# An adapter, MLP and attention kernel: both stages put into one block, the first sample's attention entry inside the MLP

## The chip, the cores and the metric

The kernel runs on one core of one Trainium2 chip. The metric is the device time of one execution in microseconds; each version is run several times and the median counts. All other times here come from one profiled execution, in microseconds from the first instruction of its span.

The engines are TensorE (PE, with PEld for its weight loads), VectorE (DVE), ScalarE (ACT), GpSimd (POOL) and SyncE (SP), whose queue issues most of the transfers. Each engine works through its own instructions in order; semaphores tie the engines together.

## The reference

The input is 8 samples of 512 tokens with 256 features, and one condition vector of 64 numbers per sample. Four steps follow each other, cut here to what matters:

```
# L0: adapter whose weights are made from the condition
Wd_b, Wu_b = Wd + 0.1*(c @ Wdd.T + bdd), Wu + 0.1*(c @ Wdu.T + bdu)
x = x + relu(x @ Wd_b.T + bd) @ Wu_b.T + bu                     # 256 -> 128 -> 256
# L1: gated MLP, its hidden activations and down weights quantised
h = x * (c @ norm_w.T + 1) * rsqrt(mean(x*x) + eps)
val, gate = split(h @ up_w.T)                                    # 256 -> 2 x 1024
x = x + act_quant(val * gelu(gate)) @ weight_quant(down_w).T
# L2: layer norm with a conditioned bias
x = (layernorm(x) * w + b + tanh(c @ lin_w.T + lin_b)) * w + b
# L3: transformer block, 16 heads of 16
x = x + a_alpha * attention(ada_rmsnorm(x)) 
x = x + f_alpha * swiglu(ada_rmsnorm(x))                         # 256 -> 1024 -> 256
```

## The kernel before, in words

All float32 products are made of three matmuls, with a high and a low part of each operand (`matmul3`, L73): high by high, high by low, low by high. So each activation that feeds a matmul is first rounded (the high part, on ScalarE or VectorE) and then subtracted (the low part, on VectorE or POOL). Weights are split in the same way.

There are two blocks of code, one after the other, and every engine ends the first before any begins the second.

**The first block**, `adapter_and_mlp` (L152), makes the adapter's weights from the condition (until about 80 us), and then runs `body(b)` for samples b = 0 to 7. A body has eight steps, u = 0 to 7. Step u does the up projection of token tile u // 2 (128 tokens), half u % 2: six matmuls of 512 columns for the gate and six for the value (`up`, L361), into the four banks of the two score pairs. ScalarE does gelu, VectorE the product. Between the steps stand, on TensorE, the transposes of the quantised activations and the down projection of the tile before (`quant_transposes`, L375, `down`, L383), and the adapter and the norm transposes of sample b + 1 (`adapter_down`, `adapter_up`, `norm_transposes`), which use the two fill banks F1 and F0. Tiles 2 and 3 of a sample are quantised and projected down in the body of the next one. VectorE finds each tile's largest value (`find_scales`, L754), adds the result to the residual with its statistics (`add_mlp`, L767), and centres the sample before (`centre`, L781). POOL does the low parts and the layer norm's product and sum (`condition`, L994). The transformer's eight half pieces of weights pass through the tile `xt` one a sample, and are split there by ScalarE (`split_weights`, L568) and POOL (`rest_weights`, L978). In sample 7 the first attention sample is normalised, transposed and modulated as an extra sample `NB`; its q and k are projected after the last body (`project_qk`, L393), among the last two tiles' down projections (L493 to L500):

```
            for b in range(NB):
                body(b)
            project_qk(0)
            quant_transposes(LAST, 2)
            project_qk(1)
            down(LAST, 2)
```

**The second block**, `transformer` (L1050), first sets ones, loads the q/k stacks of sample 0 from a scratch in DRAM, projects v (`project_v`, L1292), and computes 12 lead scores (L1455), with their row maxima on VectorE (`find_max`, L1653). Then it runs `body(b)` for b = 0 to 8, of 32 steps each. In step s of sample b, TensorE makes a pair of transposed scores (`scores_t`, L1317), which ScalarE turns into exp (`exp`, L1523), and the scores 12 steps ahead (`scores`, L1298); every second step it weighs the values (`weigh_values`, L1330). At fixed steps stand the entry of sample b + 1 (`entry_transposes`, `project_qk` at steps 7 to 10, `project_v` at 11 and 12) and the leave of sample b - 1 (output projection, norm, SwiGLU feed-forward). Body 0 has no leave part. The exp needs each row's maximum as a row of the q stack; SyncE brings it there (`store_max`, L1192). There is one score pair for the transposed scores, one for the others, and a bank T for small transposes.

The order of work on every engine is written out by hand in these bodies: an instruction that waits holds up all that stands behind it on its engine.

## Time and profile before

| | us |
|---|---|
| runs before (3) | 1172.84 to 1174.67, median 1174.3 |
| the profiled execution | 1170.97 |
| its span, first to last instruction | 1169.2 |
| TensorE busy | 1078.8 (92%), mean granted clock 0.958 |
| VectorE, ScalarE, POOL busy | 722.4 (62%), 637.7 (55%), 364.5 (31%) |

The span is 1.8 us shorter than its execution's own time; the rest lies around it. Busy time of TensorE is the time in which a matmul is under way; a busy TensorE is not one at its peak. The granted clock is the share of full speed (2.4 GHz) that it had; 0.5 is the lower of its two levels, 1.2 GHz, and numbers between are means. In a timeline row the bracket at the end tells how long the engine was idle before, and what it waited for.

### The profile page before, as it was taken

Reading aid. Unit: us, or ns where it says so; the run is one execution under the profiler, and the core shown is the slowest. Engines: PE = TensorE matmul, PEld = TensorE weight load, DVE = VectorE, ACT = ScalarE, POOL = GpSimd, SP = SyncE. Lnnn points to the kernel's source line nnn. Section 1 sums busy time; section 2 is a strip of 40 time slices with the busy share of each in tenths; the row PEclk is TensorE's granted clock in tenths of the full one; section 3 lists DMA queues with packets and bytes.
Section 4 is the critical chain, followed back from the end, with each engine's and each line's share of the span. In section 5 each row is a group of like instructions: output and inputs, shape, how many; then the busy total and the mean of one; then the engine's idle time right before and its main releaser. Section 6 shows DMA issues by size and latency. Waiting matters only on the chain.

```text
span 1169.2 us, 18665 instructions
## 1 busy us (share of the span) xinstructions
PE 1078.8 (92%) x6950; PEld 729.9 (62%) x6950; DVE 722.4 (62%) x1083; ACT 637.7 (55%) x994; POOL 364.5 (31%) x299
## 2 busy tenths in 40 slices
PE   6649999999984888999999999999999999989978
PEld 2127888888762333676566566666666666646768
DVE  1357876666767667656766665676665676665242
ACT  0316677777861466646655565564664664555431
POOL 0024566555620001322422331421332242223233
PEclk9759999999995899999999999999999999999989
DMA  9971111111013131221222121131122122100000
GB/s 341 411 207 55 54 55 55 44 48 37 18 56 108 64 110 36 97 68 28 83 58 62 55 83 37 38 127 37 38 99 65 29 82 67 53 10 2 10 10 19
DMA packets 48969, 86.37 MB, mean 74 GB/s; under 512 B 9072, under 2 KB 21232, under 8 KB 46640
## 3 DMA queue, kind: packets, MB, share of 16 engines
q1 hardware_dynamic: 44400, 80.99, 21.0%
q10 hardware_dynamic: 4480, 4.20, 1.4%
q8 instruction: 56, 0.92, 0.3%
q14 instruction: 33, 0.27, 0.1%
HBM read 61.82 MB, written 23.07 MB: 73 GB/s over the span
## 4 chain that ended last, share of the span: by engine, by line
PE 61%; DVE 3%; ACT 2%; issue 2%; POOL 1%; SPq 0%; DMA 0%; POOLq 0%; ACTq 0%; DVEq 0%
PE bank L75 12%; PE bank L1337 11%; PE bank L76 10%; PE bank L77 10%; PE score_pair L1325 8%; PE score_pair L1306 5%; DVE maxes L1659 2%; PE bank L1345 1%; ACT probs L1528 1%; PE bank L1263 1%; PE bank L1374 1%; PE bank L1354 1%; DVE act_t_lo L1690 1%; PE bank L1314 1%; SPq L1188 0%
## 5 line engine op out<-in xcount | busy, mean ns | idle before, releaser
L1659 DVE TENSOR_REDUCE maxes<-score_pair 128x2 f32<-128x1024 f32 x256 | 312.8, 1225 | 215.9 <-PE score_pair L1306 215.0
L1528 ACT ACTIVATE probs<-score_pair 128x1024 f32<-128x1024 f32 x256 | 261.6, 1022 | 220.9 <-PE score_pair L1325 220.7
L1811 POOL TENSOR_TENSOR hid_lo<-full_c,hid_hi 128x512 fp32r<-128x512 f32 x64 | 83.3, 1302 | 266.9 <-ACT hid_hi L1558 266.9
L75 PE MATMUL bank<-act_t_hi,wt_hi 128*128 128x256 f32 (+1 forms) x520 | 160.2, 308 | 1.4 <-DVE act_t_hi L1636 1.4
L76 PE MATMUL bank<-act_t_lo,wt_hi 128*128 128x256 f32 (+1 forms) x520 | 148.4, 285 | 0.0
L77 PE MATMUL bank<-act_t_hi,wt_lo 128*128 128x256 f32 (+1 forms) x520 | 148.1, 285 | 0.0
L1325 PE MATMUL score_pair<-stack_q,stack_k 49*128 49x512 f32 x512 | 128.7, 499 | 14.2 <-ACT probs L1528 11.8
L1337 PE MATMUL bank<-probs,v 128*32 128x512 f32 x1024 | 139.0, 615 | 0.3 <-issue 0.2
L75 PEld LDWEIGHTS bank<-act_t_hi,wt_hi 128*128 128x128 f32 x520 | 99.6, 192 | 60.0 <-issue 57.2
L1306 PE MATMUL score_pair<-stack_k,stack_q 48*128 48x512 f32 x512 | 111.3, 431 | 8.4 <-DVE maxes L1659 4.2
L75 PE MATMUL score_pair<-up_hi,h_hi 128*128 128x512 f32 x256 | 105.0, 410 | 2.2 <-POOL h_lo L938 2.2
L77 PE MATMUL score_pair<-up_hi,h_lo 128*128 128x512 f32 x256 | 101.0, 394 | 0.0
L76 PE MATMUL score_pair<-up_lo,h_hi 128*128 128x512 f32 x256 | 100.9, 394 | 0.0
L77 PEld LDWEIGHTS bank<-act_t_hi,wt_lo 128*128 128x128 f32 x520 | 99.7, 192 | 0.3
L76 PEld LDWEIGHTS bank<-act_t_lo,wt_hi 128*128 128x128 f32 x520 | 99.7, 192 | 0.2
L75 PE MATMUL bank<-wt_hi,hid_hi 128*128 128x256 f32 x312 | 93.9, 301 | 0.0
L1325 PEld LDWEIGHTS score_pair<-stack_q,stack_k 49*128 49x128 f32 x512 | 48.4, 185 | 70.1 <-ACT probs L1528 22.5
L76 PE MATMUL bank<-wt_lo,hid_hi 128*128 128x256 f32 x312 | 88.1, 282 | 0.0
L77 PE MATMUL bank<-wt_hi,hid_lo 128*128 128x256 f32 x312 | 87.9, 282 | 0.0
L1823 POOL TENSOR_TENSOR xres<-xn_c,xres 128x512 f32<-128x512 f32 x32 | 41.0, 1283 | 143.6 <-DVE xn_c L1706 143.6
L1552 ACT ACTIVATE xn_c<-bank 128x512 f32<-128x512 f32 x64 | 38.1, 596 | 85.4 <-PE bank L77 69.6
L750 DVE SCALAR_TENSOR_TENSOR act_out<-score_pair,rms,gelu 128x512 f32<-128x512 f32 x64 | 48.0, 750 | 55.9 <-ACT gelu L546 42.3
(176 smaller groups left out, 1980.7 us busy)
## 6 DMA issues: line engine op xcount, KB each, us to landing
qk_scratch<-split SPq DMA_DIRECT2D x28, 512.0 KB, 2.7
stack_q<-qk_scratch SPq DMA_DIRECT2D x192, 64.0 KB, 2.2
stack_k<-qk_scratch SPq DMA_DIRECT2D x192, 64.0 KB, 2.2
stage<-wdd_t SPq DMA_DIRECT2D x8, 1024.0 KB, 8.7
stage<-wdu_t SPq DMA_DIRECT2D x8, 1024.0 KB, 11.5
xt<-x_t SPq DMA_DIRECT2D x8, 512.0 KB, 3.9
xres<-x SPq DMA_DIRECT2D x8, 512.0 KB, 4.9
xt<-pieces SPq DMA_DIRECT2D x8, 512.0 KB, 3.3
```

The source lines that it names most:

```text
L75: pe.matmul(out, left[0], right[0], start=start, stop=False)
L76: pe.matmul(out, left[0], right[1], start=False, stop=False)
L77: return pe.matmul(out, left[1], right[0], start=False, stop=stop)
L750: dve.scalar_tensor_tensor(act_out[:, t % 2, g * 512:(g + 1) * 512], bank[2 * g][:, :], rms[:, b % 2, t:t + 1], gelu[:, g, :], ALU.mult, A ...
L1306: last = pe.matmul(banks[i % len(banks)][:, a, :], stack_q[r:r + 3 * DH, p, t * P:(t + 1) * P], stack_k[r:r + 3 * DH, p, :], start=True, s ...
L1325: last = pe.matmul(ST[:, a, :], stack_k[r:r + 3 * DH + 1, p, t * P:(t + 1) * P], stack_q[r:r + 3 * DH + 1, p, :], start=True, stop=True)
L1337: last = pe.matmul(PV[32 * j:32 * j + 32, :], v[:, t, VW * h:VW * h + 32], probs[:, t % 2, j, :], start=t == 0, stop=t == TT - 1)
L1528: act.activation(probs[:, t % 2, 2 * jj:2 * jj + 2, :], ST[:, :, :], ACT.Exp, scale=DH ** -0.5).then_inc(exp_ready, 1)
L1552: act.activation(gate, M[half][:, :], ACT.Tanh, scale=0.5).then_inc(tanh_ready, 1)
L1659: dve.tensor_reduce(out[:, :, 4 * jj + t], banks[i % len(banks)][:, :, :], axis=AX.X, op=ALU.max).then_inc(max_ready, 1)
L1811: pool.tensor_tensor(out, value, hi, ALU.subtract)\
L1823: pool.tensor_tensor(part, scaled.rearrange("p t d -> p (t d)"), part, ALU.add)\
```

## The change

One `Block` for both stages. Each engine runs its MLP program and then, without an end and a start of a block between, its attention program; tiles are laid out anew, by hand, so that those of both stages fit beside each other (`stack_q` and `stack_k` become four tiles each; the raw transformer weights get tiles `wt_raw` in the place of `wt_lo`). The functions of the MLP call a function `attention(b, u, place)` at marked places, which holds what moves:

- squares of sample 0 at (3, 7) (MLP sample, u), its normalising at (4, 4), its entry transposes at (4, 6) and (4, 7), rounding at (5, 1), its four q/k projections at (5, 4), (5, 6), (5, 7), (6, 0), its v projections at (6, 1), (6, 2). They all use one bank, M[1], which is F1 of the adapter. The evacuations follow one u later.
- the 12 lead scores and their maxima in sample 7, one or two in each u, in the two fill banks; the transpose of the maxima and their negation at (7, 6).
- squares of sample 1 at (7, 3). Ones are set by POOL in samples 2, 5 and 7.
- of the MLP's tail, tile 2 of sample 7 is transposed and copied before attention body 0; its down projection moves to step 0 of that body, the quantisation of tile 3 to step 3, its transposes and copy to step 6, its down projection to step 13, and the centring of samples 6 and 7 to steps 6 and 17.
- only the two half pieces of q, k, v and o weights are loaded and split in the MLP (samples 1 and 2). The six of the feed-forward are loaded after the last up projection, split by ScalarE at steps 8, 11, 14, 17, 20 and 23 of attention body 0, and by POOL after it.

The diff, cut to its core:

```diff
+    M_MS, M_NORM, M_T, M_ROUND = (3, 7), (4, 4), ((4, 6), (4, 7)), (5, 1)
+    M_QK = ((5, 4), (5, 6), (5, 7), (6, 0))
+    M_V = ((6, 1), (6, 2))
+    M_MS_1, M_NEGATE = (7, 3), (7, 6)
+
+    DOWN_2, QUANT_3, QT_3, DOWN_3, CENTRE = 0, 3, 6, 13, (6, 17)
+    FFN = (8, 11, 14, 17, 20, 23)
...
+    def leads(b, u):
+
+        if b < LAST:
+            return ()
+        n = u + u // 2
+        return ((None, n), (n, n + 1))[u % 2]
...
             for gate, done, used in ((1, gate_mm, gelu_ready), (0, value_mm, prod_ready)):
...
                 last.then_inc(done, 1)
+                attention(b, u, "gate" if gate else "value")
...
+            def attention(b, u, place):
+
+                at = (b, u)
+                if place == "value":
+
+                    if at == (5, 5):
+                        pe.wait_ge(qk_lo, 1)
+                    if at == (6, 3):
+                        pe.wait_ge(vn_ready, 2)
+                if place == "end":
+                    if at in M_T:
+                        c = M_T.index(at)
+                        pe.wait_ge(*((a_full, 1) if c else (k.m_full, b * 4 + 6)))
+                        entry_transposes(0, c)
+                    if at in M_QK:
+                        n = M_QK.index(at)
+                        if n == 0:
+                            pe.wait_ge(k.m_x1, b * 2 + 3)
+                            pe.wait_ge(k.m_wt_lo, 2)
+                        else:
+                            pe.wait_ge(qk_lo, n)
+                        if n == 1:
+                            pe.wait_ge(k.m_full, b * 4 + 6)
+                        project_qk(0, n)
+                    if at in M_V:
+                        i = M_V.index(at)
+                        pe.wait_ge(*((vn_ready, 1) if i else (qk_lo, 4)))
+                        project_v(0, i)
+                for i, n in enumerate(leads(b, u)):
+                    if n is not None and place == ("gate", "value")[i]:
+                        if n == 0:
+                            pe.wait_ge(k.m_full, NB * 4)
+                        scores(0, n // 8, n % 8, k.fill_pair)
+                if at == M_NEGATE and place == "value":
+                    pe.wait_ge(k.m_y, LAST * 4 + 1)
+                    last_use["T"] = (k.m_y, LAST * 4 + 1)
                     max_transpose(0, 0)
-            pe.wait_ge(params_in, 2 * DMA)
-            pe.wait_ge(max_ready, LEAD)
+                if at == (LAST, 7) and place == "value":
+                    pe.wait_ge(minus_ready, 1)
+
+            quant_transposes, down = mlp_tensor(pe, attention)
+            last_use["T"] = (k.m_y, NB * 4 - 2)
+            last_use[0] = last_use[1] = (max_ready, LEAD)
+            pe.wait_ge(k.m_prod, NB * 8)
             body(0, True, True, False, False)
...
+                    if b == 0:
+                        if step == DOWN_2:
+                            claim("T", k.m_y, NB * 4 - 1)
+                            down(LAST, 2)
+                        if step == 2:
+                            pe.wait_ge(k.m_qt, NB * 4 - 1)
+                        if step == QT_3:
+                            claim("T", k.m_qt, NB * 4)
+                            quant_transposes(LAST, 3, T)
+                        if step == DOWN_3:
+                            claim(0, k.m_y, NB * 4)
+                            down(LAST, 3, M[0])
...
+                    if b == 0:
+                        if step == QUANT_3:
+                            quantise(LAST, 3)
+                        if step == QT_3:
+                            copy_quant(LAST, 3, T)
+                        if step in FFN:
+                            split_weights(FFN.index(step))
...
+                    if b == 0:
+                        if step == DOWN_2:
+                            add_mlp(LAST, 2)
+                        if step == DOWN_3 + 1:
+                            add_mlp(LAST, 3, M[0])
+                        if step in CENTRE:
+                            centre(LAST - 1 + CENTRE.index(step))
...
+                if b == 0:
+                    for n in range(6):
+                        rest_weights(n, n + 3)
+                        if n == 2:
+                            norm_scale(LAST)
+                        if n in (1, 3):
+                            condition(LAST - (n == 1))
...
             def body(b, entry, attend, leave, leave_before):
-                if attend:
+                if b == 0:
+                    load_ffn(0)
+                    load_ffn(1)
+                elif attend:
                     load_stacks(b, 3)
...
                 if attend:
                     store_max(b, 1)
+                if b == 0:
+                    load_ffn(2)
+                    load_ffn(3)
                 if entry:
                     for n in range(4):
                         store_qk(b + 1, n)
+                if b == 0:
+                    load_ffn(4)
+                    load_ffn(5)
```

## Rows read from the trace of the kernel before

**Rows 1.** Stretches of the span: busy us and instructions per engine, TensorE clock, DMA share, GB/s.
```profile
275.90:307.40 31.50, 31.50 (x189) 25.70 (x187) 19.98 (x43) 23.09 (x38) 19.56 (x14) 1.00 0.10 35
307.40:336.76 29.36, 29.01 (x171) 23.10 (x169) 21.42 (x43) 24.10 (x42) 14.79 (x13) 1.00 0.00 1
336.76:381.20 44.44, 23.34 (x108) 14.86 (x106) 30.20 (x39) 11.35 (x21) 7.14 (x6) 0.71 0.35 108
381.20:400.00 18.80, 15.50 (x71) 6.29 (x71) 12.11 (x15) 9.46 (x10) 2.36 (x1) 0.79 0.15 42
415.00:450.20 35.20, 27.61 (x161) 9.44 (x159) 24.97 (x26) 22.72 (x30) 0.89 (x2) 1.00 0.28 74
```

**Rows 2.** Timeline of TensorE at the hand-over: start us, us, engine, line, tile, [idle before].
```profile
343.12 1.05 PE L389 MATMUL bank<-dn,quant_t 128*128 128x256 bf16 x8 [2.83 <-ACT quant_t L575]
...
357.34 0.55 PE L75 MATMUL bank<-wt_hi,act_t_hi 128*128 128x256 f32 x1 [9.01 <-PEq L247]
...
366.02 1.22 PE L1306 MATMUL score_pair<-stack_k,stack_q 48*128 48x512 f32 x4 [3.57 <-DMA stack_k<-qk_scratch]
...
381.22 0.80 PE L1325 MATMUL score_pair<-stack_q,stack_k 49*128 49x512 f32 x2 [2.10 <-DMA stack_q<-minus_max]
```

**Rows 3.** Timeline of TensorE in attention sample 0: transposed scores of steps 7, 13 and 31.
```profile
396.67 0.51 PE L1325 MATMUL score_pair<-stack_q,stack_k 49*128 49x512 f32 x2
...
414.77 0.50 PE L1325 MATMUL score_pair<-stack_q,stack_k 49*128 49x512 f32 x2
...
447.57 0.50 PE L1325 MATMUL score_pair<-stack_q,stack_k 49*128 49x512 f32 x2
```

**Rows 4.** Timeline of TensorE: one q/k projection to the next work; a score pair to the next.
```profile
336.76 0.48 PE L75 MATMUL bank<-act_t_hi,wt_hi 128*128 128x512 f32 x1
...
338.23 0.62 PE L379 MATMUL bank<-ident_b,quant 128*128 128x128 bf16 x8
...
403.64 0.40 PE L1306 MATMUL score_pair<-stack_k,stack_q 48*128 48x512 f32 x2
...
403.97 0.66 PE L1345 MATMUL bank<-ident,heads_t 128*128 128x128 f32 x4
```

**Rows 5.** Timeline at the end of MLP sample 4: ScalarE's queue, and sample 5's first matmul.
```profile
240.54 1.02 ACT L575 ACTIVATE quant_t<-bank 128x1024 bf16<-128x1024 bf16 x1 [1.17 <-PE bank L379]
...
241.46 1.14 ACT L558 ACTIVATE act_out<-act_out,amax 128x1024 f32<-128x1024 f32 x1
...
243.79 0.40 ACT L519 ACTIVATE squares<-xres 128x256 bf16<-128x256 f32 x1
...
244.37 0.48 PE L75 MATMUL score_pair<-up_hi,h_hi 128*128 128x512 f32 x1
...
244.78 0.67 ACT L546 ACTIVATE gelu<-score_pair,rms 128x512 f32<-128x512 f32 x1
```

**Rows 6.** The page's costliest groups: VectorE's maxima (busy, mean ns of one).
```profile
L1659 DVE TENSOR_REDUCE maxes<-score_pair 128x2 f32<-128x1024 f32 x256 | 312.8, 1225 | 215.9 <-PE score_pair L1306 215.0
```

**Rows 7.** Timeline of VectorE in MLP sample 7: scale search, residual add, next product.
```profile
330.68 1.22 DVE L757 TENSOR_REDUCE amax<-act_out 128x1 f32<-128x1024 f32 x1
...
332.20 0.48 DVE L772 SCALAR_TENSOR_TENSOR xres<-bank,dq,xres 128x256 f32<-128x256 f32 x1
...
333.29 0.75 DVE L750 SCALAR_TENSOR_TENSOR act_out<-score_pair,rms,gelu 128x512 f32<-128x512 f32 x1
```

**Rows 8.** Timeline of ScalarE: a weight split; the table load before the first exp.
```profile
259.52 1.04 ACT L570 ACTIVATE wt_hi<-xt 128x1024 fp32r<-128x1024 f32 x1
...
365.12 1.28 ACT L1528 ACT_TABLE_LOAD   x1
```

**Rows 9.** Timeline of VectorE and POOL: two centrings; POOL beside the second only.
```profile
241.43 1.37 DVE L785 TENSOR_SCALAR xres<-xres,mv,rstd 128x256 f32<-128x256 f32 x4
...
334.29 2.37 DVE L785 TENSOR_SCALAR xres<-xres,mv,rstd 128x256 f32<-128x256 f32 x4
...
334.45 1.41 POOL L938 TENSOR_TENSOR act_t_lo<-full,act_t_hi 128x512 fp32r<-128x512 f32 x1 [4.77 <-DVE act_t_hi L742]
```

More of the change, by code:

```diff
@@ L135, in build @@
[L135 to L156 removed]
+        transformer(k, adapter_and_mlp(k))
@@ L157, in adapter_and_mlp @@
+def adapter_and_mlp(k):
+    bank = k.bank
     xt_hi, xt_lo = k.act_t
-    wd = [sb(f"wd_{n}", [P, DC * BN], F32R, stack) for n in ("hi", "lo")]
-    wu = [sb(f"wu_{n}", [P, D], F32R, stack) for n in ("hi", "lo")]
-    full = sb("full", [P, DC, 2 * P], F32, stack)
+    wd, wu, full = k.wd, k.wu, k.full
     relu = full[:, :, :].rearrange("p c t -> p (c t)")
-    relu_hi = sb("relu_hi", [P, L], F32R, stack)
-    relu_lo = sb("relu_lo", [P, L], F32R, stack)
-    squares = sb("squares", [P, D], BF16, stack)
@@ L1231, in body @@
                     store_max(b + 1, 0)
[L1233 to L1239 removed]
+            load_ffn = mlp_sync(sp, None)
+            for n in range(4):
+                store_qk(0, n)
+            for g in range(QUADS):
                 load_stacks(0, g)
@@ L1292, in project_v, with scores @@
             def project_v(b, i):
-                claim(i, vn_ready, b * 2 + i + 1)
-                left = act_t if isinstance(b, int) and b == 0 else h_t
-                token_major(M[i], left, 2 * i, 1024, v_mm)
-            def scores(b, g, i, banks=(S,)):
+                if b:
+                    claim(i, vn_ready, b * 2 + i + 1)
+                token_major(fill(b, i), h_t, 2 * i, 1024, v_mm)
+            def scores(b, g, i, pair=S):
                 jj, t = divmod(i, 4)
-                n, p = b * STEPS + 8 * g + i, 2 * g + jj
+                n = b * STEPS + 8 * g + i
                 if i == 0:
                     pe.wait_ge(stack_in[g], (b + 1) * 12 * DMA)
-                wait(pe, max_ready, n + 1 - len(banks))
+                wait(pe, max_ready, n)
                 for a in range(2):
                     r = 64 * a
-                    last = pe.matmul(banks[i % len(banks)][:, a, :],
-                                     stack_q[r:r + 3 * DH, p, t * P:(t + 1) * P],
-                                     stack_k[r:r + 3 * DH, p, :], start=True, stop=True)
+                    last = pe.matmul(pair[:, a, :],
+                                     stack_q[g][r:r + 3 * DH, jj, t * P:(t + 1) * P],
+                                     stack_k[g][r:r + 3 * DH, jj, :], start=True, stop=True)
                 last.then_inc(score_mm, 1)
@@ L1379, in mlp_in @@
                 n = b * 8 + half * 4 + i
+                if b == 0 and which == 0 and half == 0 and i == 0:
+                    pe.wait_ge(k.m_wt_lo, 2 * (NG - 1))
                 if i == 0 and which == 0:
@@ L1594, in body, with attention @@
                                 split_hidden(b - 1, half, n)
-            act.wait_ge(set_ready, 1)
-            copy_v(0, 0)
-            copy_v(0, 1)
-            mean_squares_a(1)
+            def attention(b, u):
+                at = (b, u)
+                if at == M_MS:
+                    mean_squares_a(0)
+                for c in range(DC):
+                    if at == following(M_T[c]):
+                        modulate_a(0, c)
+                for n in range(4):
+                    if at == following(M_QK[n]):
+                        split_qk(0, n)
+                for i in range(2):
+                    if at == following(M_V[i]):
+                        copy_v(0, i)
+                if at == M_MS_1:
+                    mean_squares_a(1)
+            quantise, copy_quant, split_weights = mlp_scalar(act, attention)
             body(0, True, True, False, False)
```

1701 lines of the change are left out of this document (820 added, 881 removed).

## The prediction, made before the changed kernel was run

> **What bounds the kernel now.** Three views, in this order. First the table of stretches [rows 1]: in an MLP sample TensorE is busy for all of its 31.5 us at full clock, so such a sample lasts as long as its matmuls. In the last MLP sample (307.40 to 336.76 us, 29.36 long) it is nearly so. Then, from 336.76 to 381.20, TensorE is busy for 23.3 of 44.4 us at a granted clock of 0.71 (a mean of its levels 2.4 and 1.2 GHz), and the other engines are no busier: the hand-over between the stages is a hole. Second, TensorE's own timeline of that hole [rows 2]: the last down projection of MLP token tiles waits for ScalarE until 343.12, the second block's first matmul starts at 357.34, the first scores wait for the stacks' DMA until 366.02, and the loop of attention sample 0 begins at 381.22. Nothing in it is work of a bound engine. Third, attention sample 0 itself [rows 1, 3]: it runs from 381.22 to 450.2, 69.0 us, and has no leave work of a sample before it beside its own. Its steps 0 to 7 take 15.45 us to 396.67, and from step 13 (414.77) to step 31 (447.57) one step takes 32.8 / 18 = 1.82 us. There neither engine is full (TensorE 27.6, ScalarE 22.7 of 35.2 us [rows 1]); the round trip of one score pair (TensorE, exp on ScalarE, back) sets it. From 450 on the kernel has the same work in both versions.
>
> **What the change moves, and its price.** The sum is made against the profiled execution: span 1169.2 us, time 1170.97, which is 3.3 us under the median of 1174.3; I take off the same difference.
>
> (a) The hole goes: from the end of the last down projection in MLP sample 7 (336.76) to the first transposed scores (381.22) 44.5 us are removed. What was in it must now stand elsewhere.
>
> (b) Matmuls moved into MLP samples 5 and 6, where TensorE is full, cost their whole length. One q/k projection is the six matmuls from 336.76 to the next transposes at 338.23, 1.47 us [rows 4]; one v projection streams the same number of columns, so also 1.47. Four and two of them: 8.8 us. The two entry transposes move from sample 7 to sample 4 and cancel (each between 0.25, one sixth of a projection for the same columns, and the 0.66 of four transposes [rows 4]).
>
> (c) The 12 lead scores move into sample 7. At full clock a pair of them takes from 403.64 to 403.97, 0.33 us [rows 4]: 4.0 us, and 0.2 for the transpose of the maxima. They use the two fill banks, which the adapter no longer needs.
>
> (d) Waits that come with it. The first sample's entry has only one bank (M[1]), shared with the adapter. TensorE now waits at (4,7), (5,5), (5,7), (6,0), (6,1) and (6,3) for evacuations that stand in ScalarE's and VectorE's queues behind the MLP's work. ScalarE's queue after the transposes of u = 6 runs copy 240.54, quantise 241.46 to 243.79, squares, and is free for the moved evacuation at 244.78 [rows 5]. TensorE comes for it 0.4 (entry transposes) after the end of up 7 and down, which is the first matmul of the next sample at 244.37 [rows 5], so at 244.8; the evacuation (0.6 to 0.8) ends at 245.5: 0.7 us waited. The same count gives 0.6 at (5,5) and 0.4 at (5,7), where VectorE's low part comes on top but TensorE has an up projection (2.9) to do first, and nothing at the other three, where more lies between. Sum 1.7; below 0 if the queues run earlier, above 6 (1 us at each of six). I take 1.7. Queued behind TensorE's wait is the next up projection, and behind that gelu and product, which have one u of slack from their two banks.
>
> (e) VectorE in sample 7 gains 12 maxima of 1.23 us [rows 6], 14.7 us, and a negation; it loses the normalise, two roundings and the centring. Eight products of 0.75, four scale searches of 1.52 (330.68 to 332.20) and four residual adds of 1.09 (332.20 to 333.29) [rows 7] make 16.4, with the maxima 31.1, against TensorE's 29.4 - 0.8 + 4.2 = 32.8. They are nearly level, and scores 10 and 11 each wait for the maximum before: 1.0 us, between 0 and 5 (a 1.2 us wait at four of the places). ScalarE and POOL lose six weight splits in the MLP samples (1.04 us each on ScalarE [rows 8]), which hid under TensorE anyway: 0.
>
> (f) After the last down projection, the transposes of token tile 2 (at most the 0.62 of 338.23 [rows 4], taken as 0.4), and the loop starts: 336.8 + 8.8 + 4.2 + 1.7 + 1.0 + 0.4 = 352.9 instead of 381.2, **28.3 us earlier**. The store of the maxima has time: they are negated after u = 6, one u (31.5 / 8 = 3.9 us) before the loop, and TensorE waited 2.10 us for this transfer [rows 2].
>
> (g) Attention sample 0 gets longer. Steps 0 to 7: ScalarE copies tile 2 (1.02 [rows 5]) and then loads the exp table (1.28 [rows 8]), which stood in the hole before; VectorE comes with find scales and the add of tile 1 still to do, about 3 us late; the add of tile 2, the quantisation of tile 3 (2.3 on ScalarE [rows 5], at step 3, in front of the next exp), its copy (1.0) and a centring at step 6 follow. Queued behind each on its engine is an exp or a maximum, and behind that TensorE. Step by step: copy and table put the first exp 1.7 us later than before, the quantisation puts exp 4 off by 2.3, and VectorE's arrears with the add of tile 2 put scores 14 off by about 1.2, of which 0.5 lie beside the former. Step 7 then begins 20.1 us after the loop's start, not 15.45: +4.7. Two centrings: one takes 1.37 us, or 2.37 beside an instruction of POOL [rows 9]; the first mostly hides in the projections' steps (+0.7 with two weight splits there). In the 1.82 us steps VectorE has 0.6 us free, so the second costs 1.3, the add of tile 3 costs 0.5, and four weight splits of 1.04 us [rows 8] cost 0 to 0.35 each (ScalarE's idle part of a step is 0.8): 0.8; the down projection of tile 3 on TensorE 0.2. Together +2.8. TensorE's steps 0 to 7 will have idle stretches near 2 us; before the change the clock was 0.79 from 381 to 400 [rows 1]; another +1.5 for a low clock. Sum +9.7; bounds: +3 (VectorE's and ScalarE's extra work all hides), +20 (all of it, some 18 us, in series).
>
> On SyncE six weight loads and two parameter loads stand between the stores of maxima and q/k. I cost them at 0: what hides them is the time to step 20, when the stacks of sample 1 are first read. With that cover gone TensorE would wait there as it waited for the first stacks, 3.57 us [rows 2], which is inside the bound above.
>
> As to POOL and VectorE: [rows 9] show the same four instructions at 1.37 us with no row of POOL beside them, and at 2.37 with one that starts 0.16 us after them. The Trainium skill ("SBUF — State Buffer", "SBUF: two separate sides") calls the port pair of the two an exclusive lock, where the loser blocks for the other's whole instruction. As a mechanism here: six casts, moves and centrings of VectorE in sample 0 come beside POOL's new splits, and at 0.5 to 1.0 us each, the 1.0 that the two rows differ by at most, they would add 3 to 6 us, 1159 to 1162. That lies in the half excess of rival 1.
>
> **Sum:** 28.3 - 9.7 = 18.6 us off: span 1150.6, and 1174.3 - 18.6 = 1155.7 us for the median.
>
> **Rivals.** (1) The moved work costs more than its length: the one bank and the in-order queues stall TensorE at every hand-over (d at 6, e at 5) and sample 0 grows by 16. Then 44.5 - 8.8 - 4.2 - 6 - 5 - 0.4 - 16 = 4 off, and with half of these excesses 11: 1163 to 1170. For it: ScalarE's queue is just level with the point where TensorE comes [rows 5]. Against: the MLP samples leave ScalarE and VectorE about a quarter of their time [rows 1].
> (2) More is gained: nothing waits and sample 0 grows by 3 to 5: 44.5 - 13.4 - 4 = 27 off, 1147. For it: steps 0 to 7 ran at a clock of 0.79 before [rows 1], which the shorter hole may spare. Against: the exp table and the quantisation stand in front of the first exps.
> (3) Slower: the clock. If the extra gaps in steps 0 to 7, and then steps of 1.82 us with TensorE busy for 27.6 of 35.2, keep it at 1.2 GHz through sample 0, its matmuls (15.5 and 27.6 us in [rows 1], and the 15 us of projections between, counted full: 58) take about 112, and the sample with them: 43 longer against 28.3 gained, 15 us slower, 1189. It decides once the low clock lasts for about two thirds of the sample. For it: the clock was 0.79 from 381 to 400. Against: from 415 to 450 the same steps ran at 1.00 [rows 1].
> (4) No change: the hole's waits come back in full in sample 0 because a transfer or a semaphore (stacks, maxima, weight loads) is late by 15 us. Nothing in the rows points there.
>
> **Chances.** Forecast (gain 13 to 24): 0.60. Rival 1: 0.22. Rival 2: 0.11. Rival 3: 0.03. Rival 4: 0.04. About 0.2% (2.3 us) is what a measurement of this kernel can tell from no change. Faster 0.94, same 0.03, slower 0.03. The range takes the forecast's bounds and most of rivals 1 and 2: 1146 to 1166.
>
> **What would show it.** Right: first transposed scores near 353; MLP samples 5 and 6 near 36 us each, sample 7 near 33 to 34, TensorE still busy over 95% in them; no stretch of TensorE idle over 4 us between 90 and 430; sample 0 some 79 us long with the growth at steps 0 to 7 and at the second centring. Wrong: idle time of TensorE behind the evacuations of the fill bank over 6 us; a sample 7 paced by the maxima (over 36 us); sample 0 over 85 us; a granted clock under 0.9 from step 8 on; any growth after sample 0, where the forecast has none.

## The result and the profile after

The changed kernel takes **1165.93 us** (median of 4 runs, 1164.47 to 1166.23) against 1174.49 for the kernel before on the same chip (4 runs, 1172.84 to 1174.85): ratio 0.9933, 95% interval 0.9921 to 0.9945. It is faster, by some 8 us; a repeat on another chip gave some 6 (experiment 1). The forecast was 18.6 us, so less than half of it came. The profiled execution took 1165.66 us with a span of 1163.8; against the span of before this is 5.4 less, because the execution of before that was profiled was a quick one (1170.97 for a median of 1174.3). The traces are compared span with span below, 5.4 against a forecast of 18.6: 13.2 us are to be found. Executions of one kernel differ here by some 7 us (1164.0 to 1170.9 in a repeat of the changed one), and experiment 5 shows where a part of that lies.

The view by stretches first, to be held against [rows 1] (busy us and instructions of TensorE, its weight load, VectorE, ScalarE, POOL; then TensorE's granted clock, DMA share, GB/s). The cuts are the first up matmul of MLP samples 2, 3, 4 (219.90), 5, 6 and 7 and the first transposed scores (363.67), where the attention loop begins; 445.13 is the first transposed scores of attention sample 1:

```profile
156.36:187.59 31.23, 31.23 (x190) 25.68 (x187) 22.69 (x51) 23.09 (x38) 19.94 (x14) 1.00 0.10 35
187.59:219.90 32.31, 31.38 (x189) 25.60 (x187) 23.28 (x47) 22.09 (x37) 18.93 (x15) 1.00 0.11 33
...
253.75:290.28 36.53, 35.89 (x208) 29.06 (x207) 24.75 (x51) 24.83 (x43) 21.48 (x16) 1.00 0.10 36
290.28:325.62 35.34, 35.34 (x218) 29.57 (x216) 19.43 (x42) 22.50 (x36) 14.79 (x13) 1.00 0.27 84
325.62:363.67 38.05, 35.66 (x197) 24.57 (x195) 30.12 (x47) 22.02 (x37) 11.42 (x11) 1.00 0.17 47
...
363.67:370.00 6.33, 3.92 (x20) 2.02 (x18) 6.12 (x15) 4.35 (x4) 0.00 (x0) 0.76 0.35 140
370.00:390.00 20.00, 17.62 (x73) 7.05 (x73) 12.29 (x15) 10.83 (x12) 2.35 (x1) 0.56 0.15 53
390.00:410.00 20.00, 19.07 (x121) 10.40 (x118) 13.70 (x18) 14.30 (x18) 10.37 (x5) 1.00 0.53 178
410.00:430.00 20.00, 14.59 (x71) 4.71 (x69) 14.24 (x16) 11.22 (x12) 12.11 (x7) 0.83 0.31 78
430.00:445.13 15.13, 11.62 (x69) 3.99 (x68) 10.56 (x12) 10.73 (x18) 3.27 (x3) 1.00 0.21 59
```

To be seen: the hole of 44.4 us is gone, and nothing like it came back; TensorE is busy through MLP samples 5 and 6 as forecast. But the loop begins at 363.67, where 352.9 was forecast (before: 381.22 [rows 2]), sample 7 is 38 us long, and attention sample 0 takes 81.5 us (363.67 to 445.13) with the clock down in two places. From there to the end both versions take the same: 1163.8 - 445.13 = 718.7 and 1169.2 - 450.19 = 719.0.

**Before the first sample.** Lines of the timeline of the changed kernel (start, us, engine; SPq and ACTq are the queues that issue DMAs):

```profile
73.18 1.75 SPq L298 DMA_DIRECT2D wt_raw<-pieces  x2
...
73.87 0.76 PE L81 MATMUL fill_pair<-act_t_hi,wd_hi 128*128 128x512 f32 x1 [5.09 <-POOL wd_lo L863]
...
75.03 0.38 SPq L287 DMA_DIRECT2D xres<-x  x1
...
76.86 2.50 ACTq L628 DMA_DIRECT2D wub<-delta_scratch  x4
...
84.87 0.42 DVE L673 SCALAR_TENSOR_TENSOR wub<-wub,wu_base 128x256 f32<-128x256 f32 x1 [6.92 <-DMA wub<-delta_scratch]
...
86.56 0.55 PE L81 MATMUL fill_pair<-wu_hi,relu_hi 128*128 128x256 f32 x1 [9.80 <-POOL wu_lo L863]
...
93.52 0.47 PE L81 MATMUL score_pair<-up_hi,h_hi 128*128 128x512 f32 x1 [2.53 <-POOL h_lo L863]
```

The same of the kernel before:

```profile
72.67 0.76 PE L75 MATMUL bank<-act_t_hi,wd_hi 128*128 128x512 f32 x1 [5.09 <-POOL wd_lo L938]
...
75.66 2.50 ACTq L657 DMA_DIRECT2D wub<-delta_scratch  x4
...
78.49 0.43 DVE L709 SCALAR_TENSOR_TENSOR wub<-wub,wu_base 128x256 f32<-128x256 f32 x1 [1.74 <-DMA wub<-delta_scratch]
...
80.19 0.55 PE L75 MATMUL bank<-wu_hi,relu_hi 128*128 128x256 f32 x1 [4.63 <-POOL wu_lo L938]
...
87.15 0.47 PE L75 MATMUL score_pair<-up_hi,h_hi 128*128 128x512 f32 x1 [2.16 <-POOL h_lo L938]
```

The adapter's up weights (`wub`) are on the path to everything. From adapter down to adapter up it took 7.52 us before, 12.69 after. The changed kernel issues the two halves of the q/k/v weights (512 KB each) and x of sample 2 (512 KB) 1.8 to 3.7 us ahead of the `wub` loads. In the list of DMA issues between 60 and 100 us (size, median us to landing), first after, then before:

```profile
wub<-delta_scratch ACTq DMA_DIRECT2D x2, 448.0 KB, 8.4
wub<-delta_scratch ACTq DMA_DIRECT2D x2, 64.0 KB, 6.4
```

```profile
wub<-delta_scratch ACTq DMA_DIRECT2D x2, 448.0 KB, 5.6
wub<-delta_scratch ACTq DMA_DIRECT2D x2, 64.0 KB, 2.2
```

They stand in another queue (ScalarE's), and that did not protect them. The Trainium skill ("DMA: Bandwidth & Descriptors", "Issuing engines are not separate DMA queues") says that DMAs of different engines run on the same 16 DMA engines and interleave. The rows agree: 64 KB took 4.2 us longer.

**MLP sample 7.** TensorE's, ScalarE's and VectorE's lines around a wait:

```profile
328.55 0.50 PE L1229 MATMUL fill_pair<-stack_k,stack_q 48*128 48x512 f32 x2
328.99 0.62 PE L402 MATMUL bank<-ident_b,quant 128*128 128x128 bf16 x8
...
332.13 0.50 PE L1229 MATMUL fill_pair<-stack_k,stack_q 48*128 48x512 f32 x2 [1.08 <-DVE maxes L1656]
...
344.78 1.25 ACT L533 ACTIVATE gelu<-score_pair,rms 128x512 f32<-128x512 f32 x2
...
345.54 0.75 DVE L702 SCALAR_TENSOR_TENSOR act_out<-score_pair,rms,gelu 128x512 f32<-128x512 f32 x1 [2.92 <-ACT gelu L533]
346.21 1.22 DVE L1656 TENSOR_REDUCE maxes<-fill_pair 128x2 f32<-128x1024 f32 x1
...
347.48 0.50 PE L1229 MATMUL fill_pair<-stack_k,stack_q 48*128 48x512 f32 x2 [1.12 <-DVE maxes L1656]
```

A lead pair is followed by the next work after 0.44 us, not 0.33; and twice TensorE waits over a microsecond for a row maximum. At the second, VectorE itself was idle for 2.92 us: ScalarE's Gelu came late, behind the squares of sample 1 (342.76 to 344.78).

**Attention sample 0.** VectorE's centring of step 17 in the changed kernel, and TensorE's waits for the row maxima behind it:

```profile
414.87 3.42 DVE L737 TENSOR_SCALAR xres<-xres,mv,rstd 128x256 f32<-128x256 f32 x4
...
415.35 2.47 POOL L863 TENSOR_TENSOR wt_lo<-wt_raw,wt_hi 128x1024 fp32r<-128x1024 f32 x1 [2.55 <-ACT wt_hi L557]
...
419.48 0.50 PE L1229 MATMUL score_pair<-stack_k,stack_q 48*128 48x512 f32 x2 [2.54 <-DVE maxes L1656]
...
421.39 0.67 PE L1229 MATMUL score_pair<-stack_k,stack_q 48*128 48x512 f32 x2 [1.18 <-DVE maxes L1656]
```

The centring that took 1.37 us alone [rows 9] took 3.42, and the row maxima behind it held TensorE for 2.54 and 1.18 us.

**The account,** span against span. Hole: -44.5. Before the first up matmul (93.52 for 87.15): +6.4. Between first up matmul and the loop, other than the hole: (363.67 - 93.52) - (381.22 - 87.15) + 44.5 = +20.6. Attention sample 0 (81.5 for 69.0): +12.5. Sum -5.0, and the rest, 0.3, lies after 445. The forecast had 0, +16.2 and +9.7 for the three.

### The profile page after: what moved, and what is told of

Its sections match the earlier page's. It is cut to its first block, busy times and chain, and to the rows that moved or that the text cites. A ratio compares the mean times of both kernels' runs of the same rounds, so it can differ in the third digit from the quotient of the medians.

```text
span 1163.8 us, 18652 instructions
## 1 busy us (share of the span) xinstructions
PE 1080.0 (93%) x6950; PEld 728.7 (63%) x6950; DVE 716.0 (62%) x1077; ACT 637.1 (55%) x992; POOL 372.4 (32%) x306
## 4 chain that ended last, share of the span: by engine, by line
PE 65%; DVE 3%; issue 3%; ACT 3%; POOL 1%; POOLq 0%; ACTq 0%; DVEq 0%
PE fill_pair L81 13%; PE bank L1260 11%; PE fill_pair L82 10%; PE fill_pair L83 10%; PE score_pair L1248 9%; PE score_pair L1229 5%; PE bank L1268 1%; DVE maxes L1656 1%; ACT probs L1505 1%; PE score_pair L81 1%; PE score_pair L82 1%; PE score_pair L83 1%; PE bank L1299 1%; PE bank L1184 1%; PE fill_pair L1279 1%
## 5 line engine op out<-in xcount | busy, mean ns | idle before, releaser
L81 PE MATMUL fill_pair<-act_t_hi,wt_hi 128*128 128x256 f32 x512 | 156.7, 306 | 1.4 <-DVE act_t_hi L1633 1.4
L82 PE MATMUL fill_pair<-act_t_lo,wt_hi 128*128 128x256 f32 x512 | 145.2, 284 | 0.0
L83 PE MATMUL fill_pair<-act_t_hi,wt_lo 128*128 128x256 f32 x512 | 145.0, 283 | 0.0
L81 PEld LDWEIGHTS fill_pair<-act_t_hi,wt_hi 128*128 128x128 f32 x512 | 98.1, 192 | 59.8 <-issue 57.2
L82 PEld LDWEIGHTS fill_pair<-act_t_lo,wt_hi 128*128 128x128 f32 x512 | 98.2, 192 | 0.0
L83 PEld LDWEIGHTS fill_pair<-act_t_hi,wt_lo 128*128 128x128 f32 x512 | 98.2, 192 | 0.0
L81 PE MATMUL fill_pair<-wt_hi,hid_hi 128*128 128x256 f32 x320 | 96.2, 301 | 0.0
L82 PE MATMUL fill_pair<-wt_lo,hid_hi 128*128 128x256 f32 x320 | 90.3, 282 | 0.0
L83 PE MATMUL fill_pair<-wt_hi,hid_lo 128*128 128x256 f32 x320 | 90.1, 282 | 0.0
L1529 ACT ACTIVATE xn_c<-fill_pair 128x512 f32<-128x512 f32 x64 | 38.2, 596 | 85.3 <-PE fill_pair L83 69.5
```

Source lines behind the costliest of these rows:

```text
L81: pe.matmul(out, left[0], right[0], start=start, stop=False)
L82: pe.matmul(out, left[0], right[1], start=False, stop=False)
L83: return pe.matmul(out, left[1], right[0], start=False, stop=stop)
L1529: act.activation(gate, M[half][:, :], ACT.Tanh, scale=0.5).then_inc(tanh_ready, 1)
```

## The experiments

All times are medians; each ratio is to the kernel before, run in turns with it on the same chip. Where no other kernel is named, an edit is made to the changed kernel. A first repeat of the changed kernel, without any edit, stands as the reference for them.

**1. The changed kernel once more.**

> The changed kernel once more, as the reference for the experiments of the same call. Its ratio to the kernel before should be 0.9933 again, within 0.001.

Measured: 1166.26 us (11 runs, 1164.03 to 1170.85), ratio 0.9948, interval 0.9932 to 0.9964. That is 6 us under the kernel before of the same runs (1172.28). Experiments 2 and 3 ran beside it and are held against its 1166.3; experiments 4 to 7 ran on two other chips, and there the ratios are what can be compared, with this 0.9948.

**2. The loads behind the first adapter.** The two weight loads are issued in the loop after `load_xt(2)`:

```
         load_xt(1)
-        for n in (2 * G_QKVO, 2 * G_QKVO + 1):
-            load_weights(n)
         sp.wait_ge(up_lo_ready, 2 * DC)
...
             load_xt(b + 1)
+            if b == 1:
+                for n in (2 * G_QKVO, 2 * G_QKVO + 1):
+                    load_weights(n)
```

> The changed kernel with the two q/k/v/o weight loads issued after the x_t load of sample 2, which waits for the split of sample 1, and not in front of the adapter's wub load. Theory: the first adapter_up starts at 86.56 instead of 80.19 us because the wub load (8.4 us instead of 5.6 for its large part, 6.4 instead of 2.2 for its small part) shares the DMA engines with two weight loads and with x of sample 2. Taking the two weight loads away, two thirds of the bytes, gives back 3 to 4.5 us: ratio 0.9895 to 0.991. Rival: the late start is jitter or comes from the split base load; then nothing changes (0.9933).

Measured: 1161.96 us (1160.53 to 1164.8), ratio 0.9910, interval 0.9893 to 0.9928. The 448 KB loads landed after 5.5 us, the 64 KB ones after 2.6, and from adapter down to adapter up it took 8.03 us:

```profile
73.61 0.76 PE L81 MATMUL fill_pair<-act_t_hi,wd_hi 128*128 128x512 f32 x1 [5.09 <-POOL wd_lo L864]
...
81.64 0.55 PE L81 MATMUL fill_pair<-wu_hi,relu_hi 128*128 128x256 f32 x1 [5.14 <-POOL wu_lo L864]
...
88.60 0.77 PE L81 MATMUL score_pair<-up_hi,h_hi 128*128 128x512 f32 x1 [2.16 <-POOL h_lo L864]
```

With x of sample 2 held back too (SyncE waits for the second sample's rounding before it):

```
             if b == 1:
+                sp.wait_ge(xh_ready, 2)
+                sp.wait_ge(xl_ready, 2)
             load_x(b + 1)
```

> As the run before, and the load of x of sample 2 waits for the split of sample 1 too, as it did in effect before the change. Theory: all of the collision is gone, 4.5 to 5.5 us back, first adapter_up at 80.5 to 81.5, ratio 0.9885 to 0.9895. Rival: no more than with the weights alone.

Measured: 1162.18 us (1160.39 to 1163.94), ratio 0.9909, interval 0.9892 to 0.9926; adapter down to adapter up 7.51 us, as before the change. So the loads ahead of `wub` are the cause: in the traces 4.7 of the 5.2 us are the weights', 0.5 x's, and 4 us come back in the time, which does not tell the two edits apart. Adapter up itself was at 81.93, later than expected, since adapter down stood at 74.42. That start lies between 72.97 and 74.62 in the changed kernel and all its variants, against 72.67 in the one profile of before; what the 1.2 us of the first profile are was not followed further.

**3. The centring in single tiles.** One token tile a step, sample 6 at steps 10 to 13, sample 7 at 18 to 21, with POOL's parts (`condition`, `norm_scale`) put in the order that this needs:

```
-                        if step in CENTRE:
-                            centre(LAST - 1 + CENTRE.index(step))
+                        if 10 <= step < 14:
+                            centre(LAST - 1, (step - 10,))
+                        if 18 <= step < 22:
+                            centre(LAST, (step - 18,))
```

> The changed kernel with the two centrings of VectorE in attention sample 0 cut up: those of sample 6 one tile a step in steps 10 to 13, those of sample 7 in steps 18 to 21, and POOL's product, sum and norm scale moved to suit. Theory: the four instructions in a row at step 17 (3.42 us beside POOL's split) hold up a maximum, and TensorE with it, for 2.54 and then 1.18 us, and leave it at the low clock for a few us; spread they fit VectorE's 0.6 us per step: 3 to 4 us back, ratio 0.990 to 0.991. Rival: VectorE is short of time in sample 0 as a whole, and the wait only moves: under 1 us back.

Measured: 1164.89 us (1161.28 to 1170.75), ratio 0.9935, interval 0.9912 to 0.9957: not to be told from the unedited kernel. The waits of 2.54 and 1.18 us are gone, and yet sample 0 takes 81.8 us, not 81.5. The stretches of it, to compare with 410 to 430 above, and TensorE's line at the place of the old wait:

```profile
410.00:430.00 20.00, 17.81 (x71) 5.87 (x71) 12.62 (x16) 10.91 (x12) 14.55 (x8) 0.57 0.28 79
```

```profile
417.55 0.79 PE L1248 MATMUL score_pair<-stack_q,stack_k 49*128 49x512 f32 x2
...
419.47 0.80 PE L1248 MATMUL score_pair<-stack_q,stack_k 49*128 49x512 f32 x2 [0.69 <-ACT probs L1505]
```

As many rows of matmuls (71) take 17.81 us of TensorE for 14.59: the clock stood at 0.57 there, for 0.83. A transposed pair lasts 0.79 us at 1.2 GHz and 0.50 at 2.4. In this profile the wait had gone and a low clock stood in its place: it fell near 412, as in the changed kernel, and stayed low until 429. Whether the edit brought that about is not shown, as the clock of this stretch differs between executions of one code too (0.83, 0.75 and 0.67 below). That makes the clock the thing to measure (experiment 5).

**4. What makes MLP sample 7 long.** First ScalarE's squares of sample 1, put behind the Gelu of (7,2) and not ahead of that of (7,3):

```
-                if at == M_MS_1:
-                    mean_squares_a(1)
...
+            def after_gelu(b, u):
+                if (b, u) == (7, 2):
+                    mean_squares_a(1)
```

> The changed kernel with ScalarE's squares of sample 1 (four tiles, 2.0 us) moved from ahead of the last Gelu of MLP sample 7 to behind the one before it. If they are what holds that Gelu (VectorE idle 2.92 us at 345.54) and with it the maxima, the last Gelu comes 2 us earlier, TensorE's wait of 1.12 us for the maxima behind it goes, sample 7 takes 36 to 36.7 us instead of 37.5, and the time falls by 0.8 to 1.5 us. Rival: VectorE's queue of maxima sets the pace of sample 7 whatever ScalarE does; then sample 7 stays within 0.4 us of 37.5 and the time does not move.

Measured: 1164.59 us (1162.8 to 1166.75), ratio 0.9930, interval 0.9912 to 0.9948. In the trace the second wait is gone and sample 7, to the loop's start, takes 36.8 us (324.70 to 361.46) instead of 38.05: 1.3 us less. The expectation counts to the last transposes ahead of the loop, 37.5 before the edit; by that count it is 36.2, within the 36 to 36.7 that it gave. In the time it is within the uncertainty.

Then the maxima themselves, each over 128 of its 512 columns:

```
-                        find_max(0, n // 8, n % 8, k.fill_pair)
+                        find_max(0, n // 8, n % 8, k.fill_pair[:, :, 0:128])
```

> The changed kernel with each of the lead maxima inside MLP sample 7 taken over 128 of its 512 columns (this leaves out three quarters of the searched keys in those maxima; scores, exponentials and all else stay). That takes some 0.8 us from each of 12 to 16 instructions, 10 to 13 us of VectorE in sample 7. If VectorE's maxima are what sample 7 was mis-sized by, it falls from 37.5 us to 34 to 35 us (forecast had 33.7) and both waits for maxes (1.08 and 1.12 us) go: 2.5 to 3.5 us in all. Rival: most of the excess is ScalarE's place and the score pairs themselves on TensorE (pitch 0.43 us in place of 0.33): then 0.5 to 1.5 us.

Measured: 1163.61 us (1160.62 to 1164.89), ratio 0.9919, interval 0.9900 to 0.9937. The waits for maxima are down to one of 0.39 us, and sample 7 takes 36.1 us (324.05 to 360.18), 1.9 less. So VectorE's maxima and what holds them account for 1.9 us. The other 2 us over the forecast remain with the maxima cut, and by the rows they are TensorE's own: 12 pairs at 0.44 us and not 0.33 (1.3), and a step of 0.31 and not 0.23 us from an up matmul to the first matmul of another kind, once for each pair (1.0). This lies between the two theories.

**5. The clock in attention sample 0.** First the quantisation of the last MLP tile, 2.3 us of ScalarE, a step earlier (step 2, ahead of the modulation; it was at step 3):

```
+                    if b == 0 and step == 2:
+                        quantise(LAST, 3)
                     if entry:
...
-                        if step == QUANT_3:
-                            quantise(LAST, 3)
```

> The changed kernel with the quantisation of the MLP's last tile (2.3 us of ScalarE) at attention step 2 instead of 3. If its place between the exponentials is what makes TensorE wait 0.5 to 2.1 us for a probability at steps 4 to 6, and the granted clock of 0.6 behind it, the first eight steps get 1 to 2 us shorter. Rival: ScalarE owes the 2.3 us anyway, the wait only moves one step ahead: first eight steps the same within 0.5 us, time unchanged.

Measured: 1168.02 us (12 runs, 1161.68 to 1171.26), ratio 0.9950, interval 0.9932 to 0.9968: no gain in the time. In its profile step 7 begins 19.9 us after the loop's start (360.71 to 380.65), against 23.8 in the changed kernel (363.67 to 387.45), 22.6 in its repeat, and 15.45 before [rows 3]; but it has a longer low clock later on (414 to 428), 24 us in all in the sample. That execution, at 1161.93, is one of the two quickest of its twelve, of which seven lie above 1166, so it stands for few of them.

The low clock can be counted from a table of stretches: a stretch of t us at mean clock c was low for 2 x (1 - c) x t. Seven profiles have the same code from the loop's start on: the changed kernel, its repeat, and the edits that lie in the MLP alone (both of experiment 2, both of experiment 4, the first of experiment 6). The repeat's stretches:

```profile
364.71:370.00 5.29, 3.26 (x18) 1.56 (x16) 5.08 (x11) 4.35 (x4) 0.00 (x0) 0.90 0.46 170
370.00:390.00 20.00, 15.13 (x70) 6.54 (x71) 13.35 (x19) 10.66 (x12) 2.36 (x1) 0.69 0.16 53
390.00:410.00 20.00, 19.56 (x122) 10.59 (x120) 12.95 (x18) 13.93 (x18) 9.63 (x5) 1.00 0.50 174
410.00:430.00 20.00, 14.92 (x69) 4.75 (x69) 13.77 (x16) 9.95 (x12) 12.76 (x7) 0.75 0.29 78
430.00:449.67 19.67, 15.64 (x73) 5.25 (x71) 11.81 (x12) 12.41 (x19) 3.24 (x3) 0.73 0.18 50
```

and the last two stretches of the kernel with the moved fills (experiment 6), the second of them low from end to end:

```profile
410.00:430.00 20.00, 15.04 (x65) 4.85 (x65) 13.09 (x15) 11.08 (x12) 10.49 (x5) 0.67 0.28 72
430.00:448.81 18.81, 16.95 (x65) 5.19 (x58) 9.57 (x11) 9.68 (x16) 2.52 (x3) 0.50 0.11 29
```

| profile | attention sample 0, us | low clock in it, us |
|---|---|---|
| before | 69.0 | 8 |
| changed | 81.5 | 27 |
| changed, repeat | 85.0 | 34 |
| changed, weight loads late (experiment 2) | 81.7 | 34 |
| changed, weight loads and x late (experiment 2) | 81.1 | 31 |
| changed, squares moved (experiment 4) | 83.1 | 27 |
| changed, short maxima (experiment 4) | 82.6 | 27 |
| changed, fills moved (experiment 6) | 87.1 | 45 |
| centring in single tiles (experiment 3) | 81.8 | 38 |
| quantisation earlier (this experiment) | 80.6 | 24 |
| splits late (experiment 6) | 85.1 | 37 |
| four edits together (experiment 7) | 77.7 | 20 |
| six edits together (experiment 7) | 75.7 | 16 |

The seven with one code (the changed kernel to the moved fills) differ by 6 us in length and 18 us in low clock, and a straight line through them rises by 0.27 us for each us at the low level. The low clock is not all that moves the stage: with 27 us of it the stage took 81.5 to 83.1 us, with 34 us 81.7 and 85.0. Between the changed kernel and its repeat alone it is 0.5 us for each us; of the 5.2 us between their spans (the repeat's profile is its slowest execution), 3.5 are in this stage, 1.0 ahead of it and 0.7 behind. The Trainium skill ("TensorE: Matmul & The Clock Gate", "Terms") puts the penalty of throttled time at that time times one less the granted share, so at half of it for a clock of 0.5. The trace's 0.27 is below that; TensorE was not busy for all of the time. By 0.27 to 0.5, the 19 us more of low clock than before are an estimated 5 to 10 of the 12.5 us that the stage grew by, and the moved work the other 3 to 7.

What makes the clock fall in steps 16 to 21 in one kernel and not in the other was not found. In the changed kernel it fell twice there. Ahead of the first fall, near 411.5, TensorE's idle moments are like those of before (0.93 us at 409.75; before 0.82 at 419.96, where the clock stayed at 1.00). Ahead of the second, near 421.5, stand the waits of 2.54 and 1.18 us, which the kernel before has not; but with these waits shortened (experiment 6) or gone (experiment 3) the clock was low there too.

**6. Two suspects that were not it.** POOL's fills of the key stacks, ahead of the adapter's low part in MLP sample 3, moved to an idle stretch of POOL in sample 1:

```
-                if at == (2, "end"):
+                if at == (1, "bias"):
                     set_ones((0, 1))
```

> The changed kernel with POOL's two fills of the key stacks (1.84 us each) moved from MLP sample 3, where they stand ahead of the low part that the adapter's relu waits for, to an idle stretch of POOL in sample 1. If that place is what makes TensorE wait for a quantised tile at 199.77 (0.93 us) and, since the queues stay late, again in sample 4 (0.80), samples 3 and 4 get 0.9 and 0.8 us shorter: 31.4 and 33.0 instead of 32.3 and 33.9, and the time 1.5 us less at most, which is near what the rounds can tell. Rival: the waits come from the order of the queues without the old weight splits; then both stay.

Measured: 1165.2 us (12 runs, 1161.05 to 1174.61), ratio 0.9944, interval 0.9917 to 0.9972. Sample 3 takes 31.22 us (186.72 to 217.94) instead of 32.31, its wait of 0.93 us for the quantised tile is gone (the fills take 0.95 us each, 1.84 together); the wait of 0.80 in sample 4 stays, so half of the theory falls. Nothing is seen of it in the time, whose runs spread by 13 us.

The feed-forward weight splits at steps 20 to 30 (POOL's conditioning ahead of them):

```
-    FFN = (8, 11, 14, 17, 20, 23)
+    FFN = (20, 22, 24, 26, 28, 30)
```

> The changed kernel with the six feed-forward weight splits of attention sample 0 at steps 20 to 30 instead of 8 to 23, and POOL's conditioning of the last samples ahead of them. If the splits and POOL's parts between steps 14 and 20 are what makes gaps in TensorE's steps and lets the granted clock fall (0.77 to 0.89 there, 0.5 in two other runs), the clock stays at 1.00 from step 8 to 20 and sample 0 takes 76 to 79 us instead of 81.5 to 85.0. Rival: the clock falls behind the wait for the maxima of step 16 whatever the splits do; then sample 0 stays at 80 to 85 us and only the place of the low clock moves.

Measured: 1167.86 us (1166.81 to 1170.11), ratio 0.9961, interval 0.9947 to 0.9974; sample 0 85.1 us, low clock 37 us, and it fell in step 20, as in the changed kernel for the second time. The two waits for the maxima shrank to 0.51 and 0.80 us. So the place of the splits is not what brings the clock down; the rival's figure for sample 0 came (80 to 85 us), but its cause, the wait for the maxima, is not shown by this.

**7. Together.** The late loads with x, the single-tile centring, the moved squares and the earlier quantisation:

> The changed kernel with four edits together: attention weights and x of sample 2 loaded after the first adapter's load, centring spread over single tiles, squares behind the earlier Gelu, last quantisation a step earlier. By the parts: 4.0 us from the loads, 0.8 to 1.5 from the squares, 0 to 1.5 from the quantisation, 0 from the centring (its waits of 2.5 and 1.2 us went, and the granted clock stayed at 0.54 to 0.60 over the same steps instead). Sum 5 to 7 us under the changed kernel, ratio to the kernel before 0.9875 to 0.9895. Rival: each stall that goes is paid back by the clock or by the next wait, and the loads' 4 us is all: 0.990 to 0.991.

Measured: **1154.77 us** (6 runs, 1150.46 to 1164.57), ratio 0.9856, interval 0.9825 to 0.9886. It beats both kernels, by 18 and 11 us, where 5 to 7 under the changed kernel were expected. Its lines for adapter up and first up matmul, and its stretches of sample 0:

```profile
80.46 0.55 PE L81 MATMUL fill_pair<-wu_hi,relu_hi 128*128 128x256 f32 x1 [4.58 <-POOL wu_lo L868]
...
87.21 0.77 PE L81 MATMUL score_pair<-up_hi,h_hi 128*128 128x512 f32 x1 [2.41 <-POOL h_lo L868]
```

```profile
356.07:360.00 3.93, 2.39 (x16) 1.26 (x14) 3.79 (x8) 3.33 (x3) 0.00 (x0) 1.00 0.56 225
360.00:380.00 20.00, 16.51 (x90) 6.87 (x89) 13.27 (x19) 13.23 (x15) 2.37 (x1) 0.83 0.15 54
380.00:400.00 20.00, 18.81 (x120) 10.11 (x118) 16.06 (x22) 13.81 (x18) 9.58 (x5) 1.00 0.54 185
400.00:420.00 20.00, 16.25 (x71) 5.08 (x73) 14.09 (x16) 11.50 (x13) 15.22 (x8) 0.70 0.31 92
420.00:433.73 13.73, 10.49 (x57) 3.83 (x58) 9.33 (x10) 9.48 (x16) 0.88 (x2) 0.94 0.12 34
```

The first up matmul is back at 87.21 (-6.3), the stretch from it to the loop is 268.9 us for 270.2 (-1.3, the squares), sample 0 is 77.7 for 81.5 (-3.8, with 7 us less of low clock): 11.4 in the trace. Between the medians it is 11.2 to 11.5 and by the ratios 9 to 11, as the changed kernel had 0.9933 or 0.9948. By their single ratios the four edits were worth some 8 us (0.9948 less 0.9909, 0.9935, 0.9930 and 0.9950), so they may gain more together than alone; the 3 us between lie within the uncertainty of the ratios.

The same without the single-tile centring:

> The four edits that gave 1154.8 us without the spread centring (both centrings whole again, at steps 6 and 17). If the stall at the second centring (2.54 and 1.18 us) counts once the clock no longer falls at the same place, 1156.5 to 1158.5. Rival: as the spreading alone showed nothing, the clock takes back what it gives: 1154 to 1156.

Measured: 1160.78 us (1155.93 to 1164.52), ratio 0.9896, interval 0.9871 to 0.9921; in its profile sample 0 takes 78.8 us with the same 20 us of low clock. So with the low clock alike the spread saves 1.1 us in the trace; the medians are 6 us apart, half of the six runs being near 1164, and the intervals overlap. The median is above what either theory gave. The spread seems to help here; how much is open.

The four edits, with the moved fills and the late splits as well:

> The four edits together (loads, spread centring, squares, last quantisation), which gave 1154.8 us, with the moved fills and the late splits as well. If these two are worth 1.5 and 2 to 4 us: 1149 to 1152. Rival: no more than the four alone, 1154 to 1156.

Measured: 1155.64 us (1152.22 to 1161.84), ratio 0.9859, interval 0.9832 to 0.9885: no better than the four, as its rival had it, though its profile has the shortest sample 0 (75.7 us, 16 us of low clock).

## Why the forecast missed

- **(a) The hole** went in full, and TensorE has no idle stretch over 2.6 us between 100 and 445. Right.
- **Before the first sample** the prediction had no term at all. It counted SyncE's six feed-forward and two parameter loads in attention, and passed over the two q/k/v halves, which the change issues at the start in place of one at a time in the samples. This is the first failed step: +6.4 us in the trace, of which experiment 2 gives 5.2 to the loads ahead of `wub` (4.7 weights, 0.5 x).
- **(b) and (d), samples 5 and 6:** forecast 8.8 for the projections and 1.7 for waits at the one bank. Samples 5 and 6 grew by 36.53 - 31.5 = 5.0 and 35.34 - 31.5 = 3.8, 8.8 together, of it 0.46 us of wait (at 278.40, in sample 5). The other wait for the bank, 0.55 us at 253.34, is at the end of sample 4. The price and the mechanism were right, and the waits smaller: 1.0 us in all.
- **Samples 3 and 4:** they took 32.31 and 33.85 us (219.90 to 253.75) against 31.5 before. Both have an unforeseen wait for a quantised tile, 0.93 and 0.79 us; the first is from POOL's fills (experiment 6), the cause of the second is open. Sample 4 also holds the 0.55 us above and the two entry transposes, which the forecast let cancel against sample 7.
- **(c) and (e), sample 7:** forecast 4.2 + 1.0 - 0.8 = 4.4 more than before, measured 8.2 (325.62 to 363.13, the end of the last up and down, for 29.36). The mechanism (leads on TensorE, maxima level with it) was right; both terms were too small. The pair was priced in a place where another score pair or small transpose came next; among up matmuls it costs 0.52, not 0.33. And ScalarE's squares of sample 1, moved by the change, were not placed in ScalarE's queue: they hold the Gelu, it VectorE, and it TensorE (experiment 4).
- **(f)** 0.5 us for 0.4, right.
- **(g), sample 0:** +12.5 for +9.7. Step 7 came 23.8 us after the start, where 20.1 was forecast. The second failed step is the low clock, priced at 1.5 us: it is an estimated 5 to 10 (experiment 5), and the moved work with its stalls then 3 to 7, where 8.2 was forecast. So by this estimate the single stalls were over-priced, or hid, and the clock behind them was under-priced; that the sum missed by no more than 2.8 is luck, as the two errors go opposite ways. The two centrings took 2.30 and 3.42 us, where the prediction had 1.37, or 2.37 beside POOL. By the Trainium skill ("SBUF — State Buffer", "SBUF: two separate sides") the two engines' shared port pair is an exclusive lock, and the second centring, which ends 0.47 us after POOL's split, agrees. But no gain in the time was seen when the stall was taken away alone (experiment 3).
- **The rivals.** Rival 1 gave 1163 to 1170 and has the time, but by its place only in part: stalls at every hand-over of the one bank were not what came (1.0 us). Sample 0's excess and sample 7 were; half of the miss was in a stage that neither rival nor forecast looked at. Rival 3, the low clock kept through the sample, did not come: the clock was low for 27 of 81.5 us, where it needed two thirds. But its mechanism had a part, with 19 us more of low clock than before.

The miss of 13.2 us in the spans is then 6.4 (start), 4.4 (20.6 for 16.2, of it 3.8 in sample 7), 2.8 (sample 0), less the 0.3 at the end.

## What to carry to other kernels

Follow every moved load to the moment at which it is issued, and ask which small load on the path shares the DMA engines with it then: 1.5 MB ahead of a 64 KB load cost more than any wait in the stage that was rebuilt, and moving the two weight loads gave most of it back. Price an instruction in the neighbourhood where it will stand, and list what stands on each engine's queue ahead of the evacuations it waits for, the small statistics too. Where one stall is removed and the time stays, look at the granted clock of that stretch before the theory is dropped, and at how far that clock differs between executions of the same code: here one profile of each kernel was not enough to tell what the edit did from what the clock did.

## Not expected of the hardware

- The length of the low clock in one and the same stage code differed between executions: from 27 to 45 us in seven profiles, with 81.1 to 87.1 us for the stage.
- Loads of another engine's queue, issued 1.8 to 3.7 us earlier, made 64 KB land in 6.4 us for 2.2, and 448 KB in 8.4 for 5.6.
- A centring of VectorE took 1.37 us alone, and 2.30 and 3.42 in attention sample 0; a cast of 0.42 us took 2.57 (from 192.87) beside POOL's two fills of the key stacks (0.95 us each, from 193.31 to 195.15).
